# Attention scores from two float32r parts on separate row halves, row maxima handed over by quads of heads

**Profiler page.** The page is one execution under the profiler, slowest core; times in us unless marked ns, Lnnn a source line. Parts: engine busy times, 40 slices in busy tenths (PEclk is TensorE's granted clock), DMA queues, the critical chain, the costliest instruction groups (busy, mean ns, idle before and its releaser), DMA issues. The chain is left out here.

```text
span 2400.0 us, 40930 instructions
## 1 busy us (share of the span) xinstructions
PE 2065.4 (86%) x13847; PEld 1499.9 (62%) x13863; DVE 1450.6 (60%) x3033; ACT 952.9 (40%) x1634; POOL 791.3 (33%) x1122
## 2 busy tenths in 40 slices
PE   5889889888588989889888888539999999999996
PEld 3667667666344444444444444329898988899985
DVE  4677678777566666666666665465554555555543
ACT  1323323323054444454544545225444453535440
POOL 1233233233332222223222223123445444444432
PEclk9889889888689888899989998769999999999997
DMA  1232332336377676766677773122323332433347
GB/s 49 79 105 80 122 111 73 122 109 110 114 102 118 101 113 102 104 97 97 97 120 112 107 116 59 44 97 36 79 63 68 76 69 56 86 58 66 47 113 219
DMA packets 198303, 221.76 MB, mean 92 GB/s; under 512 B 27405, under 2 KB 167190, under 8 KB 198167
## 3 DMA queue, kind: packets, MB, share of 16 engines
q1 hardware_dynamic: 172244, 185.57, 36.6%
q0 software_dynamic: 24576, 33.57, 8.6%
q10 hardware_dynamic: 1348, 0.93, 0.1%
HBM read 127.20 MB, written 92.27 MB: 91 GB/s over the span
## 5 line engine op out<-in xcount | busy, mean ns | idle before, releaser
L1030 DVE TENSOR_REDUCE pmax<-s_ps 128x4 f32<-128x512 f32 x640 | 422.2, 685 | 276.1 <-PE s_ps L875 266.3
L1012 ACT ACTIVATE prob<-s_ps 128x512 f32<-128x512 f32 x640 | 368.7, 600 | 450.7 <-PE s_ps L891 448.9
L1171 POOL TENSOR_SCALAR_AFFINE_SELECT prob<-prob 128x256 f32<-128x256 f32 (+1 forms) x640 | 232.2, 365 | 607.4 <-ACT prob L1012 601.6
L872 PE MATMUL s_ps<-k_stack,q_stack 96*128 96x256 bf16 (+3 forms) x1024 | 296.1, 328 | 94.3 <-DMA k_stack<-qk_dram 55.8
L1407 PE MATMUL out_ps<-w_part,h_part 128*128 128x256 f32 x3072 | 366.6, 280 | 10.1 <-DVE out_part L1552 10.1
L1391 PE MATMUL h_ps<-exT_part,w_part 128*128 128x512 f32 x1536 | 363.0, 396 | 10.1 <-DVE exT_part L1507 7.0
L1407 PEld LDWEIGHTS out_ps<-w_part,h_part 128*128 128x128 f32 x3072 | 359.1, 190 | 11.5 <-DVE out_part L1552 11.5
L1351 POOL DMA_INDIRECT acc<-out,rows x128 | 205.9, 1608 | 417.8 <-DVE out L1555 300.0
L1391 PEld LDWEIGHTS h_ps<-exT_part,w_part 128*128 128x128 f32 x1536 | 288.8, 190 | 73.3 <-DVE exT_part L1507 7.6
L1452 ACT ACTIVATE h_raw<-h_ps,b 128x512 f32<-128x512 f32 x256 | 176.4, 689 | 311.4 <-PE h_ps L1391 189.6
L1531 DVE TENSOR_TENSOR h_part<-h_raw,h_part 128x512 fp32r<-128x512 f32 x256 | 177.3, 693 | 199.6 <-ACT h_part L1452 199.6
(11 more groups left out here) (194 smaller groups left out, 2730.1 us busy)
## 6 DMA issues: line engine op xcount, KB each, us to landing
qk_dram<-qk_parts SPq DMA_DIRECT2D x16, 1536.0 KB, 6.1
q_stack<-qk_dram SPq DMA_DIRECT2D x192, 128.0 KB, 7.8
k_stack<-qk_dram SPq DMA_DIRECT2D x192, 128.0 KB, 8.4
v_dram<-v_out SPq DMA_DIRECT2D x16, 1024.0 KB, 8.3
v<-v_dram SPq DMA_DIRECT2D x16, 1024.0 KB, 12.6
w_raw<-in_W SPq DMA_DIRECT2D x16, 1024.0 KB, 5.8
x_in<-in_x SPq DMA_DIRECT2D x16, 512.0 KB, 9.0
acc<-x1b SPq DMA_DIRECT2D x16, 512.0 KB, 2.9
```

The costliest lines, as they stand in the source:

```text
L872: pe.matmul(s1_ps[:, (j * FILLS + f) % 2, col:col + (t + 1) * P], qst[slot][0:SCORE_ROWS, h, t * P:(t + 1) * P], kst[slot][0:SCORE_ROWS, h ...
L1012: nc.scalar.activation(prob[:, j % SLOTS, f, :], s2_ps[:, (j * FILLS + f) % 2, :], ACT.Exp, scale=DK ** -0.5).then_inc(s.e_done, 1)
L1030: nc.vector.tensor_reduce(pmax[:, j % UNIT, f * NB:(f + 1) * NB], s1_ps[:, (j * FILLS + f) % 2, :].rearrange("p (k n) -> p k n", n=P), AX. ...
L1171: nc.gpsimd.affine_select(out=block, in_=block, compare_op=ALU.is_ge, fill=0.0, base=0, pattern=[[0, len(cols)], [1, P]][2 - len(block.sha ...
```

**Timings so far.**

- median of three runs: 2399.61 us (2397.26 to 2399.67)
- the profiled execution: its time, its span: 2401.73 us, 2400.0 us
- TensorE busy: 2065.4 us (86%)
- VectorE busy: 1450.6 us (60%)
- ScalarE busy: 952.9 us (40%)
- GpSimd busy: 791.3 us (33%)
- granted TensorE clock, mean: 0.907

**Reference program.**

```python
# 1. non-local block, per image
attn = softmax(einsum('bno,bom->bnm', theta, phi)); y = einsum('bnm,bmo->bno', attn, g)
x = batchnorm(einsum('co,bno->bcn', w_w, y)) + x
# 2. causal attention on layer-normed tokens, 16 heads of dk = 16, T = 512
qkv = ln(t) @ w_qkv + b_qkv                      # q, k, v per head
scores = einsum('bhqd,bhkd->bhqk', q, k) * dk ** -0.5
scores = where(tril, scores, -inf)
t = t + (softmax(scores) @ v) @ w_out + b_out
# 3. expert layer: softmax gates, each of 8 experts takes its top 128 tokens of each image
t = t + scatter(G * (gelu(ln(t)[I] @ W1 + b1) @ W2 + b2))
```

**Modification.** Queries and keys are cut into two float32r parts instead of three bfloat16 parts, ScalarE writing the first from PSUM and VectorE the second. The stack holds three pairings, 48 rows and two maximum rows, for even heads from partition 0 and for odd heads from partition 64, with half as many columns of heads. Fills are dealt in the order of a quad, even and odd heads in turn, so that the maxima of one fill and the scores of the fill beside it use different row halves. The mask of a whole fill is added by two 64-row matmuls after the scores of that step. Row maxima are transposed and loaded for each quad. `mask` of GpSimd and the exponentials take the same fills in the new order. The core of the diff:

```diff
-QK_TERMS = [(0, 0), (0, 1), (1, 0), (1, 1), (0, 2), (2, 0)]
+QK_TERMS = [(0, 0), (1, 0), (0, 1)]
 SCORE_ROWS = len(QK_TERMS) * DK
+SIDE = 64
 TERMS = [(0, 0), (0, 1), (1, 0)]
...
 def load_stacks(sp, keep, b, half, q, k, loaded):
 
     qk_v = keep.qk_dram.rearrange("b (o t) s (h d) n -> b o t s d h n", o=2, d=DK)
-    heads = slice(half * HEADS // 2, (half + 1) * HEADS // 2)
-    for n, terms in enumerate(QK_TERMS):
-        for o, (part, dst) in enumerate(zip(terms, (q, k))):
-            sp.dma_start(dst[n * DK:(n + 1) * DK, heads, :], qk_v[b, o, half, part]).then_inc(loaded, 16)
+    pairs = slice(half * HEADS // 4, (half + 1) * HEADS // 4)
+    for x in range(2):
+        for n, terms in enumerate(QK_TERMS):
+            for o, (part, dst) in enumerate(zip(terms, (q, k))):
+                row = x * SIDE + n * DK
+                sp.dma_start(dst[row:row + DK, pairs, :].bitcast(F32), qk_v[b, o, half, part][:, x::2, :])\
+                    .then_inc(loaded, 16)
...
+            lo, hi = slice(0, SIDE), slice(SIDE, P)
+            pool.tensor_copy(keep.pick[lo, 0, :], ident_bf[lo, :])
+            pool.tensor_copy(keep.pick[hi, 1, :], ident_bf[hi, :])
+            pool.tensor_copy(keep.pick[lo, 1, hi], ident_bf[lo, lo])
+            pool.tensor_copy(keep.pick[hi, 0, lo], ident_bf[hi, hi])
+            for i in range(2):
+                pool.tensor_copy(keep.mask[lo, 0, i, :], mask_q[lo, :])
+                pool.tensor_copy(keep.mask[hi, 1, i, :], mask_q[hi, :])
+                pool.tensor_copy(keep.mask[lo, 1, i, hi], mask_q[lo, lo])
+                last = pool.tensor_copy(keep.mask[hi, 0, i, lo], mask_q[hi, hi])
+            link(last)
...
             def queries_keys(b):
                 if past(b, 1):
-                    act.wait_ge(s.parts_dve, 2 * b)
-                    act.wait_ge(s.parts_pool, 2 * b)
+                    act.wait_ge(s.parts_stored, 16 * b)
                 for i, bank in enumerate(QK_BANKS):
                     act.wait_ge(s.qk_done, 4 * b + i + 1)
-                    nc.scalar.activation(qk[:, i, :], side_ps[:, bank, :], ACT.Identity, bias=keep.qk_b[:, i:i + 1])\
-                        .then_inc(s.qk_read, 1)
+                    nc.scalar.activation(parts[:, i, 0, :], side_ps[:, bank, :], ACT.Identity,
+                                         bias=keep.qk_b[:, i:i + 1]).then_inc(s.qk_high, 1)
...
-        def cut(eng, link, i, done):
-
-            link(eng.tensor_copy(parts[:, i, 0, :], qk[:, i, :]))
-            link(eng.tensor_tensor(qk_rest[:, i, :], qk[:, i, :], parts[:, i, 0, :], ALU.subtract))
-            link(eng.tensor_copy(parts[:, i, 1, :], qk_rest[:, i, :]))
-            eng.tensor_tensor(parts[:, i, 2, :], qk_rest[:, i, :], parts[:, i, 1, :], ALU.subtract).then_inc(done, 1)
...
-            def queries(b):
-                if past(b, 1):
-                    dve.wait_ge(s.parts_stored, 16 * b)
-                link = chain(dve, s.parts_dve_step, 6, b)
-                for i in range(2):
-                    dve.wait_ge(s.qk_read, 4 * b + i + 1)
-                    cut(nc.vector, link, i, s.parts_dve)
+            def queries_keys(b):
+                for i, bank in enumerate(QK_BANKS):
+                    dve.wait_ge(s.qk_high, 4 * b + i + 1)
+                    nc.vector.scalar_tensor_tensor(parts[:, i, 1, :], side_ps[:, bank, :], keep.qk_b[:, i:i + 1],
+                                                   parts[:, i, 0, :].bitcast(F32), ALU.add, ALU.subtract)\
+                        .then_inc(s.qk_read, 1)
...
-            def keys(b):
-                if past(b, 1):
-                    pool.wait_ge(s.parts_stored, 16 * b)
-                link = chain(pool, s.parts_pool_step, 6, b, keep.passed)
-                for i in range(2, 4):
-                    wait_apart(pool, s.qk_read, 4 * b + i + 1, keep.passed)
-                    cut(nc.gpsimd, link, i, s.parts_pool)
...
+    def of_quad(j, f):
+
+        g = FILLS * (j % 2) + f
+        return g % 2, g // 2
+
...
-        qst = [first.q_stack, m.sb("q_stack1", [ROWS, HEADS, N], BF16)]
-        kst = [first.k_stack, m.sb("k_stack1", [ROWS, HEADS, N], BF16)]
+        qst = [first.q_stack, m.sb("q_stack1", [P, HEADS // 2, N], F32R)]
+        kst = [first.k_stack, m.sb("k_stack1", [P, HEADS // 2, N], F32R)]
         v = [m.sb(f"v{i}", [P, NB, HEADS, DV]) for i in range(2)]
         pmax = m.sb("pmax", [P, UNIT, FILLS * NB])
-        mx = m.sb("mx", [P, UNIT, 2, NB])
+        mx = m.sb("mx", [P, SQ])
         mxT = m.sb("mxT", [P, SQ])
-        mrow = m.sb("mrow", [P, MAX_PARTS, SQ], BF16)
+        mrow = m.sb("mrow", [P, MAX_PARTS, SQ], F32R)
...
-            def load_max(unit, slot, half):
-
-                sp.wait_ge(s.mrow_ready, unit + 1)
+            def load_max(b, slot, quad):
+
+                sp.wait_ge(s.mrow_ready, QUADS * b + quad + 1)
                 for part in range(MAX_PARTS):
-                    row = qst[slot][SCORE_ROWS + part:SCORE_ROWS + part + 1, half * HU:(half + 1) * HU, :]
+                    at = SCORE_ROWS + part
+                    rows = qst[slot][at:at + SIDE + 1:SIDE, 2 * quad:2 * quad + 2, :].bitcast(F32)
                     for i in range(P // SQ):
-                        sp.dma_start(row.rearrange("o h (t i n) -> o i (h t) n", t=NB, n=SQ)[:, i],
-                                     mrow[i * SQ:(i + 1) * SQ, part, :]).then_inc(s.mrow_loaded, 16)
+                        sp.dma_start(rows.rearrange("x y (t i n) -> x i (y t) n", t=NB, n=SQ)[:, i],
+                                     mrow[i * SQ:i * SQ + SQ // 2, part, :].bitcast(F32)).then_inc(s.mrow_loaded, 16)
...
-                    load_max(2 * b + 1, slot, 1)
                     if more:
                         load_qk(b + 1, 1 - slot, 1)
-                if j == 7 and more:
-                    load_max(2 * b + 2, 1 - slot, 0)
+                if j in (1, 3):
+                    load_max(b, slot, 2 + j // 2)
+                elif j in (5, 7) and more:
+                    load_max(b + 1, 1 - slot, j // 2 - 2)
...
-                    pe.wait_ge(qk_loaded[slot][half], 16 * 2 * len(QK_TERMS) * turn)
+                    pe.wait_ge(qk_loaded[slot][half], 16 * 4 * len(QK_TERMS) * turn)
                 if past(b, 1) or j * FILLS + f >= 2:
                     pe.wait_ge(s.max_done, n - 1)
-                for x, t, col in MAX_FILLS[f]:
-                    h = 2 * j + x
-                    pe.matmul(s1_ps[:, (j * FILLS + f) % 2, col:col + (t + 1) * P],
-                              qst[slot][0:SCORE_ROWS, h, t * P:(t + 1) * P], kst[slot][0:SCORE_ROWS, h, 0:(t + 1) * P],
-                              start=True, stop=False)
-                    mm = pe.matmul(s1_ps[:, (j * FILLS + f) % 2, col + t * P:col + (t + 1) * P],
-                                   keep.ident_bf[:, :], keep.mask_q[:, :], start=False, stop=True)
-                mm.then_inc(s.s1_done, 1)
+                x, fill = of_quad(j, f)
+                rows = slice(x * SIDE, x * SIDE + SCORE_ROWS)
+                for y, t, col in MAX_FILLS[fill]:
+                    pair = j // 2 * 2 + y
+                    pe.matmul(s1_ps[:, x, col:col + (t + 1) * P], qst[slot][rows, pair, t * P:(t + 1) * P],
+                              kst[slot][rows, pair, 0:(t + 1) * P], start=(col == 0), stop=False)
+
+            def mask_max(j, f):
+
+                x, fill = of_quad(j, f)
+                rows = slice(x * SIDE, (x + 1) * SIDE)
+                ends = [col + (t + 1) * P for _, t, col in MAX_FILLS[fill]]
+                size = N // 2 if len(ends) == 2 and ends[1] - ends[0] == N // 2 else P
+                block = s1_ps[:, x, :].rearrange("p (k n) -> p k n", n=size)[:, -len(ends):, size - P:size]
+                pe.matmul(block, keep.pick[rows, 0, :], keep.mask[rows, 0, 0:len(ends), :], start=False, stop=False)
+                pe.matmul(block[:, :, SIDE:P], keep.pick[rows, 1, :], keep.mask[rows, 1, 0:len(ends), SIDE:P],
+                          start=False, stop=True).then_inc(s.s1_done, 1)
 
             def scores(b, slot, j, f):
 
                 n = FILLS * (PAIRS * b + j) + f
                 if isinstance(b, int) and b == 1 and j == 0 and f == 0:
-                    pe.wait_ge(s.minus_ones, 1)
-                if j % UNIT == 0 and f == 0:
-                    pe.wait_ge(s.mrow_loaded, ROW_LOADS * (2 * b + j // UNIT + 1))
+                    pe.wait_ge(s.minus_ones, 2)
+                if j % 2 == 0 and f == 0:
+                    pe.wait_ge(s.mrow_loaded, ROW_LOADS * (QUADS * b + j // 2 + 1))
                 if past(b, 1) or j * FILLS + f >= 2:
                     pe.wait_ge(s.e_done, n - 1)
-                for x, kb, col in EXP_FILLS[f]:
-                    h = 2 * j + x
-                    bank = s2_ps[:, (j * FILLS + f) % 2, :]
-                    mm = pe.matmul(bank[:, col:col + N - kb * P], kst[slot][:, h, kb * P:(kb + 1) * P],
-                                   qst[slot][:, h, kb * P:N], start=True, stop=True)
```

(125 more changed lines are left out.)

**After the run.** New time over old: 1.0115, so slower.

| | before | changed |
|---|---|---|
| median of seven runs | 2398.97 us (2392.59 to 2399.97) | 2426.76 us (2407.18 to 2443.66) |
| ratio, 95% interval | | 1.0115 (1.0066 to 1.0165) |
| the profiled execution: its time, its span | 2401.73, 2400.0 us | 2426.76, 2425.0 us |
| TensorE, VectorE, GpSimd busy | 2065.4, 1450.6, 791.3 us | 2102.8, 1381.0, 664.6 us |
| granted TensorE clock, mean | 0.907 | 0.868 |

The changed kernel is about 1.2% slower. The traces are cut into stages by two starts on TensorE: the first product for the row maxima, and the first product of the routing.

The account below looks back on a forecast made before the run. TensorE was taken to bound attention, with VectorE not far behind. The sum was 2399.6 - 128 (overlap) + 32 (stack loads) - 35 (projection) = 2269 us, stated as 2268, range 2180 to 2375 us.

Parts of the forecast that it names:

- The maxima of one fill run beside the exponentials' scores of another, on the two row halves; that takes 0.25 us from a fill, 128 us in all at 0.20: Attention: side-by-side row halves leave some 6,650 column times in ten fills on TensorE; 640 fills save 128 us.
- the price of a column: Attention on TensorE: 0.445 ns a column, from a 512-column product taking 171 ns longer than a 128-column one.
- The way to a slower kernel: halves that don't overlap, and float32r that costs more (2490 us): Attention on TensorE: 0.2 us more a fill, less the projection's gain, about 2490 us; slower had chance 0.09.
- Shorter images leave the stack loads less time, 32 us more: Attention's stack loads: same bytes in shorter images, larger packets helping some; charged 2 us an image, 32 us.
- Handing the maxima over by quads of heads has slack: Attention's transfers of row maxima: small transfers are added, with two pairs of slack each; no time charged.
- The projection gives back 35 us: Projection stage: three-part cutting falls from eight VectorE passes to four and GpSimd's part goes; 2.2 us an image, 35 us.

**Why the prediction was wrong.**

The prediction was 2268 us (2180 to 2375) with a chance of 0.88 for faster; the measured time is 2426.76 us, 1.2% slower than before. The main cause: with products on 48, 50 and 64 of TensorE's rows its granted clock in attention was 0.76 and not 0.89. In full-clock terms attention shrank from about 808 to 728 us (an estimate, length times mean clock), but it took 957.5 us and not 907.8. What shows it is a pair of kernels with the same float32r products in the same sequence, none side by side: on 48 to 64 rows attention took 1386.4 us at a clock of 0.58, with 20 us on end at 0.50 without an idle moment, and on 112 and 128 rows 933.9 us at 0.95. In the slower of the two the clock rose 20 times while maxima were computed, each time in or just behind the output projection's or transposes' products on all 128 rows and 128 columns.

- *The maxima of one fill run beside the exponentials' scores of another, on the two row halves; that takes 0.25 us from a fill, 128 us in all at 0.20.* The mechanism is real: 384-column products of the two halves started 10 ns apart. The step that failed is the price of a column, taken as 0.445 ns from rows at the old clock, as if the clock would stay; it fell to 0.76, and a 512-column score product went from 400 to 582 ns. At 0.89 the 728 us would be about 818 us, 90 us less than before, near the 128 us forecast; the clock ate this and 50 us more. Against the kernel with every product on all rows and no overlap (934 us x 0.95 = 887 us) the overlap is worth about 160 us at full clock. The same 887 us against 808 before shows a cost that the sum had at nothing: float32r products, the new order and the longer masks took about 80 us more at full clock.
- *The way to a slower kernel: halves that don't overlap, and float32r that costs more (2490 us).* The halves do overlap. Float32r costs something: with the same tiles read as bfloat16 the kernel took 2380.16 us, some 45 us less in attention, at a clock of 0.78. That is a part of the loss, but not the fall of the clock. The prediction named no way in which the clock would fall.
- *Shorter images leave the stack loads less time, 32 us more.* Wrong sign. TensorE's waits for the stacks fell from 55.8 to 15.0 us in the stage; at the clock of 0.95, with every product on all rows, they were 12.3 us.
- *Handing the maxima over by quads of heads has slack.* Overlooked: one buffer for the maxima in flight. VectorE stood 57.7 us until the transfers had emptied it. But with a second buffer the kernel took 2417.27 us against 2426.76, with intervals that overlap, and a clock of 0.74. It was not the cause.
- *The projection gives back 35 us.* Right in kind, a little large: 27.8 us. VectorE no longer keeps TensorE waiting for `yn`, the non-local block's normalised output (40.1 us in eleven images before), but a new wait for the second part of queries and keys, 31.6 us in twelve images, took some of it.

On the clock, the Trainium skill, TensorE: Matmul & The Clock Gate, in Part 1, tells of two states, idle at 1.2 GHz and busy at 2.4 GHz. The kernel on all rows agrees (0.95 in attention). The one on one half does not: busy 97% of the stage by the profile, and at 0.58, so here the measurement decides. Part 3 there says that products in distinct row groups run at the same time; the 10 ns between their starts agree.

What stays open: whether the lower clock goes with how few rows are used or with the 64-row form of the products, as no run used all 64 rows of both halves for scores and maxima. Few rows alone do not fix the level either: with only the maxima of the kernel before cut to 64 rows, the same products ran at 0.50 for the first 149 us of attention and at 0.93 from 1000 to 1300 us. What makes a full clock fall is not pinned down. Nor is it shown what the changed kernel would take at a held clock; the 818 us are worked out.

**What to carry to other kernels.**

Packing small contractions side by side on TensorE saves columns but can cost the clock: before counting on it, look at the granted clock of one stretch with the new products, not at busy shares. If products with few rows must run in sequence, let them span all rows of the array, with zeros where there is no data: a column took the same time on 48 and on 112 rows at one clock, and the clock was kept (0.95 against 0.58). Alternate 64-row and full products as little as possible; each change took 0.10 us.

**What the runs showed of the hardware.**

- TensorE can stay at its lower clock for 20 us while it is never idle (1112 to 1132 us, products on one row half, clock 0.50).
- With all scores, maxima and masks on one row half the clock never rose in the first 150 us of attention, and each of the 20 rises before the last maxima product came in or just behind the output projection or transposes on all 128 rows.
- Each change between a 64-row and a full product took 0.10 us; with the maxima alone cut from 96 to 64 rows and all else as before, the kernel took 2559.12 us and not 2393.18.
- A float32r maxima product of 512 columns at full clock held back the next start for 0.34 us, a bfloat16 one on 96 rows for 0.22 us. The prediction's sum had taken both types as equal. The columns are not what takes longer: a float32r score product of 512 columns in the kernel on all rows held back a mask of 128 columns behind it for 0.24 us. What remains may be the weights, 0.19 us a load in float32r and 0.10 us in bfloat16, loaded behind short masks; no run separates it.
- The runs of the changed kernel scatter more (2407.18 to 2443.66 us) than those before (2392.59 to 2399.97), and time roughly follows clock: 2407.18 us at a mean of 0.877, 2442.45 us at 0.855.
